# A second ring for a tile's target row and gate, lists loaded two tiles further on, and an expert number read before a copy

## The diff under test

VectorE copies columns 1 and 2 of each tile's list into `kept`, another ring of 8 slots, one tile before it stages that tile's w1. The scatter and the gate multiply read `kept`. SyncE loads the list of tile t+2 in the iteration in which it loads the weights of tile t, and before these; its waits for `y_out` are replaced by waits for the copy of tile t-6 (`lists_kept`) and for the transpose of tile t-6 (`tx_done`). The weights now wait for `tile_done` alone. ScalarE reads the expert number of a tile before the copy that precedes its gelu.

```diff
@@ -265,6 +265,7 @@
         last_i = sb("last_i", [1, 1], I32)
 
         lt = sb("lt", [P, RING, 4], I32)
+        kept = sb("kept", [P, RING, 2], I32)
 
         slow_src = sb("slow_src", [P, SC], I32)
         slow_dst = sb("slow_dst", [P, SC], I32)
@@ -336,6 +337,7 @@
         y_out = [sem(f"y_out{s}") for s in range(RING)]
         xg_in = [sem(f"xg_in{s}") for s in range(RING)]
         w_in = [sem(f"w_in{s}") for s in range(RING)]
+        lists_kept = sem("lists_kept")
         tx_done, tx_ready, w1_ready, h_done, h1_ready, tile_done, y_ready = (
             sem("tx_done"), sem("tx_ready"), sem("w1_ready"), sem("h_done"), sem("h1_ready"), sem("tile_done"), sem("y_ready"))
 
@@ -472,6 +474,14 @@
             for s in range(2):
                 sp.wait_ge(list_out[s], 16 * list_out_total(s))
             last = sp.value_load(last_i[0:1, 0:1], min_val=1, max_val=TMAX)
+
+            def load_list(t, s):
+                code = sp.value_load(tile_i[0:1, 0, ds(t, 1)], min_val=0, max_val=(8 * NEXP * RING) - 1)
+                at = sp.snap(((code >> CE) & (NEXP - 1)) * LROWS + ((code >> CJ) & (CAP // P - 1)) * P)
+                sp.dma_start(lt[:, s, :], lists[ds(at, P), :]).then_inc(list_in[s], 16)
+
+            for t in range(2):
+                load_list(t, t)
             with sp.Fori(0, TLOOP // RING) as i:
                 with sp.If(i * RING < last + 1):
                     for s in range(RING):
@@ -481,11 +491,14 @@
                             e = sp.snap((code >> CE) & (NEXP - 1))
                             j = sp.snap((code >> CJ) & (CAP // P - 1))
                             ws = sp.snap(code & (RING - 1))
-                            sent, used, at = sp.to_reg(i * 16 + 16), sp.to_reg(t + 1), sp.snap(e * LROWS + j * P)
+                            used, turned = sp.to_reg(t + 1), sp.to_reg(t + 3)
                             sp.wait_ge(tiles_ready, 1)
-                            sp.wait_ge(y_out[s], sent)
                             sp.wait_ge(tile_done, used)
-                            sp.dma_start(lt[:, s, :], lists[ds(at, P), :]).then_inc(list_in[s], 16)
+                            with sp.If(t + 2 < last + 1):
+                                sp.wait_ge(tiles_ready, 1)
+                                sp.wait_ge(lists_kept, used)
+                                sp.wait_ge(tx_done, turned)
+                                load_list(t + 2, (s + 2) % RING)
                             with sp.If(j == 0):
                                 sp.dma_start(w1s[:, ds(ws, 1), :, :].rearrange("p s k h -> p (s k) h"),
                                              w1[ds(e, 1), :, :].rearrange("e (k p) h -> p (e k) h", p=P)).then_inc(w_in[s], 16)
@@ -614,7 +627,7 @@
                             done = pool.to_reg(t + 3)
                             pool.wait_ge(tiles_ready, 1)
                             pool.wait_ge(y_ready, done)
-                            pool.indirect_dma_start(ytab, bass.IndirectOffsetOnAxis(ap=lt[:, s, 1:2], axis=0), yo[:, s, :], None,
+                            pool.indirect_dma_start(ytab, bass.IndirectOffsetOnAxis(ap=kept[:, s, 0:1], axis=0), yo[:, s, :], None,
                                                     bounds_check=2 * N - 1, oob_is_err=False
                                                     ).then_inc(y_out[s], 16)
                         fetch(t + AHEAD, i + (s + AHEAD) // RING, s + AHEAD)
@@ -806,9 +819,11 @@
                 act.wait_ge(tx_done, t + (RING + 1))
                 nc.scalar.copy(xT[:, s % 2], tx_ps[s % 2]).then_inc(tx_ready, 1)
 
-            def gelu(t, s):
+            def expert_of(t):
                 code = act.value_load(tile_i[0:1, 0, ds(t, 1)], min_val=0, max_val=(8 * NEXP * RING) - 1)
-                e = act.snap((code >> CE) & (NEXP - 1))
+                return act.snap((code >> CE) & (NEXP - 1))
+
+            def gelu(t, s, e):
                 act.wait_ge(tile_done, t + (RING - 1))
                 act.wait_ge(b1_ready, 1)
                 act.wait_ge(h_done, t + 3)
@@ -823,11 +838,12 @@
                     for s in range(1, RING + 1):
                         t = i * RING + s
                         with act.If(t < last):
+                            e = expert_of(t - 1)
                             turned(t + 1, s + 1)
-                            gelu(t - 1, s - 1)
+                            gelu(t - 1, s - 1, e)
                         with act.Else():
                             with act.If(t < last + 1):
-                                gelu(t - 1, s - 1)
+                                gelu(t - 1, s - 1, expert_of(t - 1))
 
 
             nc.scalar.preload_act_table(ACT.Sqrt)
@@ -1192,6 +1208,7 @@
             dve.sem_inc(x_made, 2)
             dve.sem_inc(y_ready, 2)
             dve.sem_inc(tx_ready, 2)
+            dve.sem_inc(lists_kept, RING - 2)
             dve.sem_inc(h1_ready, 2 * HK)
             dve.tensor_copy(iota_two[:, :, :], iota[:, 0:P].unsqueeze(2).to_broadcast([P, P, 2]))
 
@@ -1548,12 +1565,18 @@
             def result(t, i, s):
                 code = dve.value_load(tile_i[0:1, 0, ds(t, 1)], min_val=0, max_val=(8 * NEXP * RING) - 1)
                 ws = dve.snap(code & (RING - 1))
-                dve.wait_ge(y_out[s], i * 16 + 16)
                 dve.wait_ge(tile_done, t + (RING + 1))
                 dve.tensor_tensor(yo[:, s, :], y_ps[s % 2], b2s[:, ds(ws, 1), :].rearrange("p s d -> p (s d)"), ALU.add)
                 dve.drain()
-                dve.tensor_scalar(yo[:, s, :], yo[:, s, :], lt[:, s, 2:3].bitcast(F32), None, ALU.mult).then_inc(y_ready, 1)
-
+                dve.tensor_scalar(yo[:, s, :], yo[:, s, :], kept[:, s, 1:2].bitcast(F32), None, ALU.mult).then_inc(y_ready, 1)
+
+            def keep_list(i, s):
+                dve.wait_ge(list_in[s], i * 16 + 16)
+                dve.wait_ge(y_out[s], i * 16 + 16)
+                dve.tensor_scalar(kept[:, s, :], lt[:, s, 1:3], 0, None, ALU.logical_shift_right).then_inc(lists_kept, 1)
+
+            keep_list(0, 0)
+            keep_list(0, 1)
             dve.wait_ge(b1_ready, 1)
             stage_w1(0, 0, 0)
             stage_w1(1, 0, 1)
@@ -1562,6 +1585,7 @@
                     for s in range(1, RING + 1):
                         t = i * RING + s
                         with dve.If(t < last):
+                            keep_list(i + (s + 1) // RING, (s + 1) % RING)
                             stage_w1(t + 1, i + (s + 1) // RING, (s + 1) % RING)
                             result(t - 1, i, s - 1)
                         with dve.Else():
```

## What the kernel has to compute

```python
# x: 6250 x 256; src, dst: about 206,250 edges; 64 experts, top 2; all float32
m    = segment_sum((feats * rsqrt(deg_out))[src], dst) * rsqrt(deg_in)
x    = m @ W_gc + b_gc + feats @ W_res + b_res
vals, idx = top_k(x @ Wg + bg, 2);  gates = softmax(vals)
# every expert's nodes, in the order in which they chose it:
h1   = gelu(h @ w1[e] + b1[e])                 # 256 -> 512
y    = gate * (h1 @ w2[e] + b2[e])             # 512 -> 256, summed over a node's two experts
z    = x + y;  z = (z - mean) * rsqrt(var + eps) * gamma + beta   # over the nodes
out  = layernorm(feats + z)
```

## The kernel as it stood

| what | value |
|---|---|
| time, median of 3 runs | 1813.85 us (1813.53 to 1817.74) |
| time of the profiled execution / its span | 1817.54 us / 1815.7 us |
| busy: PE, DVE, ACT, POOL | 1514.0, 1144.3, 956.2, 571.2 us |
| PE busy from 1300 to 1400, 1400 to 1500, 1500 to 1600 us | 98.62, 99.12, 99.22 us of 100 |
| PE busy from 1180 to 1190 us, granted clock | 3.96 us of 10, 0.88 |
| PE busy from 1190 to 1200 us, granted clock | 9.94 us of 10, 0.78 |
| PE busy from 1220 to 1230 us, granted clock | 6.67 us of 10, 0.93 |
| issues of `lt<-lists`, median to landing | 1.7 us |

### Its profile

The page is one execution under the profiler, slowest core; times in us unless marked ns, Lnnn a source line. Parts: engine busy times, 40 slices in busy tenths (PEclk is TensorE's granted clock), DMA queues, the critical chain, the costliest instruction groups (busy, mean ns, idle before and its releaser), DMA issues.

```text
span 1815.7 us, 43481 instructions
## 1 busy us (share of the span) xinstructions
PE 1514.0 (83%) x11532; PEld 1248.7 (69%) x11533; DVE 1144.3 (63%) x2355; ACT 956.2 (53%) x1546; POOL 571.2 (31%) x462
## 2 busy tenths in 40 slices
PE   4797566999999999999999994989999999994320
PEld 3676454777777777777777773878888888883210
DVE  6797988677677776776777753323333333335896
ACT  1356538777777777777777751323333333330115
POOL 1757500111112111121111203435455545540671
PEclk9898876999999999999999996999999999998665
DMA  8201345000000000000000004786676567557404
GB/s 250 90 25 42 107 149 167 19 19 12 23 12 12 23 12 23 12 12 23 12 23 12 12 15 133 226 264 197 203 227 213 187 216 226 179 186 278 152 0 141
DMA packets 163470, 187.71 MB, mean 103 GB/s; under 512 B 33364, under 2 KB 131703, under 8 KB 163266
## 3 DMA queue, kind: packets, MB, share of 16 engines
q1 hardware_dynamic: 143666, 149.93, 25.8%
q0 software_dynamic: 18144, 35.99, 6.5%
q10 hardware_dynamic: 1616, 1.28, 0.3%
HBM read 140.89 MB, written 51.34 MB: 106 GB/s over the span
## 4 chain that ended last, share of the span: by engine, by line
PE 63%; DVE 8%; issue 8%; ACT 7%; DMA 4%; SPq 4%; POOL 3%; DVEq 1%; ACTq 1%; POOLq 0%
PE banks L996 27%; PE banks L1115 12%; PE banks L1106 11%; PE banks L984 8%; ACT counts_r L749 4%; POOL work L550 2%; POOL work L555 2%; PE banks L1088 2%; DVE big L1594 1%; DVE work L1201 1%; PE banks L1015 1%; DVE big L1625 1%; DMA big<-ytab 1%; ACT work L645 1%; DVE big L1588 1%
## 5 line engine op out<-in xcount | busy, mean ns | idle before, releaser
L749 ACT CAST counts_r<-banks 128x784 fp32r<-128x784 f32 x392 | 584.5, 1598 | 200.4 <-PE banks L984 195.5
L996 PE MATMUL banks<-parts_r,counts_r 128*128 128x512 f32 x2401 | 617.5, 403 | 25.5 <-ACT counts_r L749 21.5
L996 PEld LDWEIGHTS banks<-parts_r,counts_r 128*128 128x128 f32 x2401 | 435.2, 189 | 129.0 <-issue 45.6
L1201 DVE TENSOR_TENSOR work<-edge,iota_two 128x1024 bf16<-128x1024 bf16 (+1 forms) x784 | 436.5, 622 | 85.3 <-PE banks L984 75.7
L584 POOL DMA_INDIRECT lists<-entry,slot x98 | 115.7, 1180 | 689.0 <-DVEq L1442 638.6
L1106 PE MATMUL banks<-work 128*128 128x128 f32 x1984 | 248.1, 279 | 1.4
L1115 PE MATMUL banks<-big,work 128*128 x992 | 245.9, 391 | 2.2 <-ACT work L816 1.0
L1106 PEld LDWEIGHTS banks<-work 128*128 128x128 f32 x1984 | 235.6, 195 | 5.5 <-issue 5.4
L984 PEld LDWEIGHTS banks<-work 128*128 128x128 bf16 x3136 | 156.2, 99 | 81.9 <-issue 70.1
L984 PE MATMUL banks<-work 128*128 128x98 bf16 x3136 | 193.9, 210 | 21.7 <-DVE work L1201 9.6
L1115 PEld LDWEIGHTS banks<-big,work 128*128 128x128 f32 x992 | 179.2, 190 | 39.4 <-issue 14.7
(11 more groups left out here) (201 smaller groups left out, 1246.7 us busy)
## 6 DMA issues: line engine op xcount, KB each, us to landing
work<-in_L_gnn_w_dram SPq DMA_DIRECT2D x64, 512.0 KB
big<-in_L_gnn_w_dram SPq DMA_DIRECT2D x64, 512.0 KB
ytab<-zeros SPq DMA_DIRECT2D x1, 12416.0 KB
big<-in_L_gnn_b_dram SPq DMA_DIRECT2D x64, 128.0 KB
restab<-big SPq DMA_DIRECT2D x7, 896.0 KB, 4.1
big<-xtab SPq DMA_DIRECT2D x7, 896.0 KB, 11.0
res_mem<-restab SPq DMA_DIRECT2D x24, 256.0 KB, 2.7
xtab<-pair_mem SPq DMA_DIRECT2D x24, 256.0 KB, 2.2
```

Source lines behind the costliest of these rows:

```text
L749: nc.scalar.copy(counts[h][:, :, i * WB * WN:(i + 1) * WB * WN].rearrange("p b (h w) -> p h w b", h=2), built_ps[i % 2][:, :, 0:WB * WV // ...
L996: last = pe.matmul(agg_ps[h], counts[h][:, b, :], parts[:, b, :], start=(b == 0), stop=(b == NB - 1))
L1201: return dve.tensor_tensor(hot, digits.rearrange("p (c t) -> p c t", t=2).unsqueeze(2).to_broadcast([P, c, n, 2]), iota_two[:, 0:n, :].uns ...
```

## Forecast, written ahead of the run

TensorE was taken to bound the expert stage. From 1813.9 us, 13 us for the gaps at the loads of x and 3 us at the start gave 1798; 2 us added for partial closing made 1800 us, range 1793 to 1812.

## On the chip

New time over old: 1.0254, so slower.

| what | before | after |
|---|---|---|
| time, median | 1815.27 us (8 runs, 1812.54 to 1818.91) | 1861.38 us (8 runs, 1859.01 to 1863.78) |
| time of the profiled execution / its span | 1817.54 / 1815.7 us | 1863.02 / 1861.2 us |
| PE busy, DVE busy in the span | 1514.0, 1144.3 us | 1506.7, 1170.3 us |
| PE busy from 1300 to 1600 us | 296.96 us | 265.01 us |
| transposes (two for a tile) recorded from 1300 to 1600 us | 148 | 134 |

The change makes the kernel slower: the ratio is 1.0254, with a 95% interval of 1.0242 to 1.0265. TensorE does the same work in nearly the same busy time, and it waits in the long run of tiles, where it did not before: a tile takes 0.43 us more.

A forecast was written before the change was run, and what follows sets the result against it.

The forecast's parts named there:

- nothing in the change shortens that: Expert stage: TensorE, 99% busy from 1300 us on at 4.03 us a tile, sets the bound, which the change leaves alone.
- The gaps at the loads of x close, 13 us: Two gaps where TensorE starves around SyncE's three x loads, 8 us and up to 5 us, should close: about 13 us.
- 3 us at the start: Stage start: with both lists issued first, tile 1's transpose comes about 4 us earlier, less some weight delay: 3 us gained.
- SyncE gets an estimated 0.9 us of new work against 0.75 us of slack: SyncE's loop, every iteration: second code read, test and waits may put it 0.15 us behind per tile, 18 us in all.
- A lead of six tiles, 24 us, covers the deficit: Expert stage: SyncE's lead of six tiles, 24 us, was to absorb its falling behind by 18 us in all.
- The strongest way to the other side: SyncE's new work nearer 1.2 us: 56 us over 124 tiles, lead covers about 30, giving 1824 us; chance of slower 0.08.

## Afterwards

### Why the prediction was wrong

The main cause is that SyncE, whose work was counted as hidden, became the engine that sets the pace. It reads a second code (the number that says which expert and which list a tile has), tests and waits for every tile. In the long run of tiles, 1300 to 1600 us, a tile takes 4.48 us where it took 4.05 before. Three runs show it. The new work alone, a test, two waits and a read whose value is thrown away, put into the kernel before, made it 34.7 us slower (1849.36 us against 1814.69). The change with each code kept in a register and read once took 1786.84 us, 74.5 us less than the change. The change with the list loaded in its own tile's iteration, with one read and no inner test, took 1776.65 us, 84.7 us less.

The prediction went through these steps.

- TensorE, 99% busy with 4.03 us a tile (4.05 by the transposes recorded), bounds the stage and nothing in the change shortens that: wrong. With ScalarE's earlier read of the expert number alone the kernel took 1791.96 us, 23.0 us less than before, at 3.80 us a tile. The read stood between the copy of the transposed rows and the gelu, 0.62 us of idle ScalarE in each tile, in a loop from transpose to copy to gelu to layer 2. TensorE's busy time had hidden it. With the earlier read, layer 2 begins 1.79 us after layer 1 and its eight matmuls are recorded with 1.89 us; before, it began 1.91 to 1.98 us after layer 1 and was recorded with 1.99 us, and hardly any of that was counted as idle. The prediction gave this part no value; in the change it has none, since with the read put back the changed kernel took 1860.86 us against 1861.38.
- The gaps at the loads of x close, 13 us: wrong. With lists two tiles ahead the weights came late in place of the lists at the first loads, as the weights still stand behind the loads of x. The changed kernel has waits of 2.58, 6.30 and 5.34 us there. Even with each code read once TensorE waited 7.8 us for w1.
- 3 us at the start: the mechanism was right. The first layer 1 began at 1119.85 us against 1122.50 us, 2.65 us earlier.
- SyncE gets an estimated 0.9 us of new work against 0.75 us of slack, 0.15 us per tile too much: the direction was right and the sizes were not. An iteration grew by 0.9 us with weights and by 1.1 us without, and a tile took 0.43 us more than the 4.05 us before. That is 53 us over 124 tiles where the sum had 18.
- A lead of six tiles, 24 us, covers the deficit: this is the step that failed. A ring of eight slots permits such a lead and does not give it. SyncE starts the stage with none (TensorE waits 9.42 us for the first gather), and earns one only by being faster than the tiles are used up. Before it was; after it is not: VectorE waits 60 times for weights, 168.3 us in all. So the deficit is paid. Even a lead of 24 us would have covered 24 of the 53.
- The strongest way to the other side, 1.2 us of new work and 1824 us, named the right mechanism at a chance of 0.08. It too subtracted the lead, 30 us there and 24 in the sum above, and the gains of 16 us, and without these its own 56 us of deficit give 1870 us, near the 1861 measured.

With the measured terms the sum comes out. From ScalarE's first copy of transposed rows to its last, the stage takes 517.7 us before and 565.5 us after, 47.8 us more. The slower pace is 53 us of it, and what is lost outside the pace, at the start and at the loads of x, falls from an estimated 15.5 us (517.7 - 124 x 4.05) to 10 us (565.5 - 124 x 4.48). The first copy comes 2.9 us earlier. That leaves 45 of the 46.1 us by which the kernel became slower.

The parts of the change, then: ScalarE's read is worth -23.0 us alone. The second ring with weights and lists that no longer wait for a scatter adds about -15 us to it: 1776.65 us with both against 1791.96 us with the read alone, from two chips on which the kernel before took 1814.69 and 1814.96 us. Some 7 of the 15 us lie at the loads of x: TensorE waits 4.9 us for gathers there with both and 11.7 us with the read alone, and is busy 74.58 us and 67.59 us of the 80 from 1170 to 1250 us. What else the 15 us consist of was not separated. The look-ahead by two tiles, with its second read, costs 84.7 us and takes all of it back. A kernel that looks ahead and reads once is 10.2 us slower than one that does not look ahead; it keeps the inner test, and TensorE waits 7.8 us for w1 in it, and these two were not tried apart.

### What to carry to other kernels

A DMA-issuing engine can be the bottleneck without a busy time: take the distance from issue to issue where it waits for nothing, as its time per iteration, and compare that with the bound engine's time per tile before adding a register read or a branch to its loop. The absence of waits in its queue is a hint and no proof: look whether other engines wait for what it issues. A ring's depth is a lead only after the producer has been faster for long enough; a producer slower than the consumer has no lead to spend. And an engine at 99% busy may still be waiting inside its groups: compare the same group's length in another kernel, and look for idle time without a releaser ("issue") on the engines that feed it.

### What the runs showed of the hardware that was not expected

- Reading one code from SBUF into a register costs SyncE some 0.6 us: with one such read less per tile an iteration with weights took 4.77 us and not 5.40, and the kernel 74.5 us less, 0.60 us for each of 124 tiles. For ScalarE reading and taking apart a code is some 0.5 us (0.62 us of idle time against 0.10 us). The four DMA issues of an iteration with weights are 1.48 us together.
- ScalarE's earlier read is worth 23.0 us or nothing, depending on an engine that it does not touch: it took 23.0 us off the kernel before, and the changed kernel takes 1861.38 us with it and 1860.86 us without.
- TensorE's recorded busy time hardly told a faster kernel from a slower one: 99.49 us of 100 from 1400 to 1500 us with ScalarE's earlier read against 99.12 us before, while 79 tiles and not 74 went through from 1300 to 1600 us.
